# Causal attention stage: values products two items at a time, V's bias and gate moved off TensorE

### What does this kernel compute?

```python
xn = (x - mu) / jnp.sqrt(var + 1e-06) * ln_g + ln_b
qkv = xn @ w_qkv.T + b_qkv                      # q, k, v
scores = jnp.einsum('bhqd,bhkd->bhqk', q, k) * scale
scores = jnp.where(causal[None, None], scores, -jnp.inf)
probs = jax.nn.softmax(scores / TEMP, axis=-1)
gate = jax.nn.sigmoid(xn @ w_ent.T + b_ent)
gate = jnp.clip(gate, 0.1, 2.0)[:, None, None, :, 0]
probs = probs * gate
out = jnp.einsum('bhqk,bhkd->bhqd', probs, v)
out = out.transpose(0, 2, 1, 3).reshape(b, s, h)
return (out @ w_out.T + b_out) * 0.1
```

### What was edited?

- Values products (L813) are issued for two items in a row, in the third beat of each odd item, for the items three and two before it (`AV_LAG` 2); `pf` gets a fourth buffer. This is every eighth beat: 6, 14, 22, ... 94.
- The slots of the shared products are moved so that none falls on these beats: `M1` from 6 to 7, `PJ`, `AT`, `V`, `OT` and `M0` by one beat here and there.
- L778 and the three pieces of the bias are gone. The bias comes as a tile `bv` spread over all 128 partitions, and VectorE adds it when it reads the values out of `psM` (one instruction per slot). The gate's column is made in the four slots of the first group only.
- ScalarE's exponential is taken in these four slots, with the gate's bias; the three gate instructions of VectorE run once per batch on 8 columns, at beats 55 to 57. GpSimd multiplies `vx[0]` (in place) and `vx[1]` (from `vst`) by the gate, 128x1024 elements each, after beat 64 of a step with `hg` 1 and after beat 10 of one with `hg` 0; ScalarE's copy L477 is gone.

```diff
-AV_LAG, AV_BEAT = 1, 2
-RING = 3
+AV_LAG, AV_BEAT = 2, 2
+RING = 4
...
-        M1_SLOT = 6
+        M1_SLOT = 7
         XT_SLOT = (9, 12, 15, 18)
-        PJ_SLOT = {0: (21, 27, 33, 39), 1: (9, 15, 21, 27)}
-        AT_SLOT = (48, 51, 54, 57)
+        PJ_SLOT = {0: (23, 28, 33, 39), 1: (9, 15, 20, 26)}
+        AT_SLOT = (48, 51, 55, 58)
         Y_SLOT = (66, 71, 76, 81)
-        V_SLOT = (36, 41, 46, 51, 65, 70, 75, 80)
-        OT_SLOT = {0: {45: 3, 60: 0, 86: 1, 89: 2}, 1: {33: 3, 56: 0, 62: 1, 85: 2}}
-        M0_SLOT = {0: 63, 1: 59}
+        V_SLOT = (36, 41, 47, 52, 65, 71, 76, 81)
+        GATE_SLOT, VX0_SLOT, VX1_SLOT = 55, 64, 10
+        OT_SLOT = {0: {45: 3, 61: 0, 87: 1, 90: 2}, 1: {32: 3, 55: 0, 61: 1, 85: 2}}
+        M0_SLOT = {0: 63, 1: 58}
...
+                    if f["vals"] and n == VX0_SLOT:
+
+                        need(pool, v_gate, 3 * (b + 2))
+                        need(pool, v_sum, 8 * (b + 1) + 4)
+                        pool.tensor_tensor(vx[0][:, :, :, 0:HD], vx[0][:, :, :, 0:HD],
+                                           gate[:, 3, :].unsqueeze(2).unsqueeze(3).to_broadcast([P, NT, HG, HD]),
+                                           ALU.mult).then_inc(vx_ok[0], 1)
+                    if f["main"] and hg == 0 and n == VX1_SLOT:
+
+                        need(pool, v_sum, 8 * (b + 1))
+                        need(pool, av, ITEMS * u)
+                        pool.tensor_tensor(vx[1][:, :, :, 0:HD], vst[:].rearrange("p t (h d) -> p t h d", d=HD),
+                                           gate[:, 3, :].unsqueeze(2).unsqueeze(3).to_broadcast([P, NT, HG, HD]),
+                                           ALU.mult).then_inc(vx_ok[1], 1)
...
-                    if f["main"] and hg == 0 and n == 8:
-
-                        need(act, av, ITEMS * u)
-                        need(act, v_gated, 8 * (b + 1))
-                        act.activation(vx[1][:, :, :, 0:HD], vst[:].rearrange("p t (h d) -> p t h d", d=HD), ACT.Copy)\
-                            .then_inc(v_cp, 1)
...
                         if g == 0:
                             need(v, av, ITEMS * u)
-                            v.tensor_tensor(vx[0][:, 2 * t:2 * t + 2, :, 0:HD], src.rearrange("p t (h d) -> p t h d", d=HD),
-                                            gate[:, 3, :].unsqueeze(2).unsqueeze(3).to_broadcast([P, 2, HG, HD]),
-                                            ALU.mult).then_inc(v_gated, 1)
+                            v.tensor_tensor(vx[0][:, 2 * t:2 * t + 2, :, 0:HD], vs.rearrange("p t (h d) -> p t h d", d=HD),
+                                            bv[:, 0, :].rearrange("p (h d) -> p h d", d=HD).unsqueeze(1).to_broadcast([P, 2, HG, HD]),
+                                            ALU.add).then_inc(v_sum, 1)
...
-                        for c in range(PARTS):
-                            pe.matmul(o, ones_row[:], bvp[:, c, g, :], start=c == 0, stop=False)
+                        C = P if g else P + 1
                         for kt in range(KT):
-                            last = pe.matmul(o, xnT[:, kt, tok:tok + P], wv[:, kt, g, :], start=False, stop=kt == KT - 1)
+                            last = pe.matmul(psM[:, C * part:C * part + C], xnT[:, kt, tok:tok + P], wv[:, kt, g, 0:C],
+                                             start=kt == 0, stop=kt == KT - 1)
...
-                    if h == AV_BEAT and (f["main"] if m >= AV_LAG else f["tail"]):
-                        pu, pm = item_back(u, m, AV_LAG)
-                        values(pu, pm, hg if m >= AV_LAG else 1 - hg)
+                    if h == AV_BEAT and m % 2 == 1 and (f["main"] if m > AV_LAG else f["tail"]):
+                        for lag in (AV_LAG + 1, AV_LAG):
+                            pu, pm = item_back(u, m, lag)
+                            values(pu, pm, hg if m > AV_LAG else 1 - hg)
```

More of the change, by code:

```diff
@@ L111, in causal_attention @@
         vst = sb("vst", [P, NT, P])
-        gate = sb("gate", [P, 4, 2])
+        gate = sb("gate", [P, 4, NT])
         m2 = sb("m2", [P, HG, NT, 2])
@@ L147, in causal_attention @@
         v_gate = sem("v_gate")
-        v_clip = sem("v_clip")
-        v_gated = sem("v_gated")
-        v_cp = sem("v_cp")
+        v_sum = sem("v_sum")
+        vx_ok = [sem(f"vx{g}_ok") for g in range(2)]
         pj_ps = sem("pj_ps")
@@ L472, in step @@
                             act.activation(oT[:, c, :], psO[:], ACT.Copy).then_inc(o_cp, 1)
-                    if f["main"] and hg == 0 and n == 8:
-                        need(act, av, ITEMS * u)
-                        need(act, v_gated, 8 * (b + 1))
-                        act.activation(vx[1][:, :, :, 0:HD], vst[:].rearrange("p t (h d) -> p t h d", d=HD), ACT.Copy)\
-                            .then_inc(v_cp, 1)
-                    if f["vals"] and n - 2 in V_SLOT:
-                        k = V_SLOT.index(n - 2)
[L481 to L486, removed]
+                    if f["vals"] and n - 2 in V_SLOT[0:4]:
+                        k = V_SLOT.index(n - 2)
+                        need(act, v_ps, 8 * (b + 1) + k + 1)
+                        need(act, v_gate, 3 * (b + 1))
+                        need(act, bias_ok, 1)
+                        act.activation(gate[:, 0, 2 * k:2 * k + 2], psM[:, 0:2 * (P + 1)].rearrange("p (t c) -> p t c", t=2)[:, :, P], ACT.Exp, bias=bg[:, 0:1],
+                                       scale=-1.0).then_inc(gate_exp, 1)
                     if f["pre"] and n - 1 in XT_SLOT:
@@ L653, in step @@
                         k = V_SLOT.index(n - 2)
-                        e = 8 * (b + 1) + k
-                        need(v, gate_exp, e + 1)
-                        need(v, v_gated, e)
-                        v.tensor_scalar(gate[:, 1, :], gate[:, 0, :], 1.0, None, ALU.add).then_inc(v_gate, 1)
-                        need(v, v_gate, 2 * e + 1)
-                        v.reciprocal(gate[:, 2, :], gate[:, 1, :]).then_inc(v_gate, 1)
-                    if f["vals"] and n - 3 in V_SLOT:
-                        k = V_SLOT.index(n - 3)
-                        e = 8 * (b + 1) + k
-                        g, t = divmod(k, 4)
-                        need(v, v_gate, 2 * e + 2)
-                        v.tensor_scalar(gate[:, 3, :], gate[:, 2, :], 0.1, 2.0, ALU.max, ALU.min).then_inc(v_clip, 1)
-                        need(v, v_clip, e + 1)
-                        src = psM[:, 0:2 * (P + 1)].rearrange("p (t c) -> p t c", t=2)[:, :, 0:P]
+                        g, t = divmod(k, 4)
@@ new lines, in step @@
+                    if f["vals"] and 0 <= n - GATE_SLOT < 3:
+                        e = 3 * (b + 1) + n - GATE_SLOT
+                        need(v, v_gate, e)
+                        if n == GATE_SLOT:
+                            need(v, gate_exp, 4 * (b + 2))
+                            need(v, vx_ok[1], b + 1)
+                            v.tensor_scalar(gate[:, 1, :], gate[:, 0, :], 1.0, None, ALU.add).then_inc(v_gate, 1)
+                        elif n == GATE_SLOT + 1:
+                            v.reciprocal(gate[:, 2, :], gate[:, 1, :]).then_inc(v_gate, 1)
+                        else:
+                            v.tensor_scalar(gate[:, 3, :], gate[:, 2, :], 0.1, 2.0, ALU.max, ALU.min).then_inc(v_gate, 1)
@@ L735, in _ @@
             pe.wait_ge(consts, 11)
-            pe.wait_ge(consts_v, 6)
+            pe.wait_ge(consts_v, 5)
             def step(b, hg, mid):
@@ L808, in values @@
                     if pm == 0 and g == 0:
-                        need(pe, v_gated, 8 * b + 4)
+                        need(pe, vx_ok[0], b + 1)
                     if pm == 0 and g == 1:
-                        need(pe, v_cp, b + 1)
+                        need(pe, vx_ok[1], b + 1)
                     for h in range(4):
```

41 lines of the change are left out of this document (18 added, 23 removed).

### Where does the old version spend its time?

The page is one execution under the profiler, slowest core; times in us unless marked ns, Lnnn a source line. Parts: engine busy times, 40 slices in busy tenths (PEclk is TensorE's granted clock), DMA queues, the critical chain, the costliest instruction groups (busy, mean ns, idle before and its releaser), DMA issues. The chain is left out here.

```text
span 2772.2 us, 49225 instructions
## 1 busy us (share of the span) xinstructions
PE 2487.2 (90%) x16171; PEld 1361.9 (49%) x16171; DVE 1835.0 (66%) x4416; ACT 1498.3 (54%) x3327; POOL 613.6 (22%) x547
## 2 busy tenths in 40 slices
PE   1799999999999989999998499999999987999992
PEld 0444454444444445445553266666666654455451
DVE  3677777777776777777671366676666873467674
ACT  1056665665656647666567155666655223555551
POOL 3000020120301202112021222222122135354513
PEclk8689999999999999999999699999999998999996
DMA  3624442534243434424220300000000002233413
GB/s 90 91 52 66 79 80 53 101 63 79 64 70 79 64 63 94 75 44 86 47 52 21 114 16 9 16 16 9 16 14 10 1 10 95 84 81 80 94 41 84
DMA packets 125774, 159.64 MB, mean 58 GB/s; under 512 B 22792, under 2 KB 83509, under 8 KB 125416
## 3 DMA queue, kind: packets, MB, share of 16 engines
q1 hardware_dynamic: 116296, 141.53, 25.0%
q0 software_dynamic: 9216, 14.78, 2.7%
HBM read 105.05 MB, written 61.74 MB: 60 GB/s over the span
## 5 line engine op out<-in xcount | busy, mean ns | idle before, releaser
L621 DVE TENSOR_REDUCE m<-psS 128x1 f32<-128x512 f32 (+3 forms) x1536 | 809.4, 550 | 368.5 <-PE psS L834 287.4
L532 ACT ACTIVATE pf<-psT 128x512 f32<-128x512 f32 (+3 forms) x1536 | 685.6, 491 | 363.8 <-PE psT L846 250.9
L831 PE MATMUL psS<-ks,qs 96*128 96x512 bf16 (+3 forms) x1536 | 516.6, 341 | 46.3 <-DMA ks<-part_scratch 24.3
L843 PE MATMUL psT<-qs,ks 99*128 99x512 bf16 (+3 forms) x1536 | 500.3, 330 | 10.3 <-ACT pf L532 9.4
L813 PE MATMUL psO<-pf,vx 128*32 128x512 f32 (+3 forms) x3072 | 328.5, 500 | 1.3 <-ACT oT L472 0.6
L831 PEld LDWEIGHTS psS<-ks,qs 96*128 96x128 bf16 x1536 | 153.7, 100 | 292.4 <-DVE m L621 160.5
L1440 POOL TENSOR_TENSOR l_pn<-l_pr,l_rs 128x1024 f32<-128x1024 f32 x64 | 121.4, 1898 | 549.1 <-DVE l_rs L1637 549.1
L834 PE MATMUL psS<-mask_qk,ident_b 128*128 128x128 bf16 x1024 | 230.9, 226 | 0.0
L846 PE MATMUL psT<-mask_kq,ident_b 128*128 128x128 bf16 x1024 | 224.6, 221 | 0.0
L843 PEld LDWEIGHTS psT<-qs,ks 99*128 99x128 bf16 x1536 | 151.5, 99 | 124.8 <-ACT pf L532 49.5
L1408 POOL DMA_INDIRECT chosen_scratch<-h_xb,rowT x128 | 128.4, 1003 | 120.9 <-DVE h_xb L1798 77.1
(11 more groups left out here) (258 smaller groups left out, 4141.0 us busy)
## 6 DMA issues: line engine op xcount, KB each, us to landing
qs<-part_scratch SPq DMA_DIRECT2D x192, 128.0 KB, 6.3
ks<-part_scratch SPq DMA_DIRECT2D x192, 128.0 KB, 6.6
part_scratch<-qp SPq DMA_DIRECT2D x16, 768.0 KB, 3.6
part_scratch<-kp SPq DMA_DIRECT2D x16, 768.0 KB, 5.2
xin<-in_L_attn_x_dram SPq DMA_DIRECT2D x8, 1024.0 KB, 9.9
xres<-in_L_attn_x_dram SPq DMA_DIRECT2D x8, 1024.0 KB, 12.1
x_scratch<-xn SPq DMA_DIRECT2D x32, 256.0 KB, 2.2
l_xu<-x_scratch SPq DMA_DIRECT2D x16, 512.0 KB, 3.9
```

Source lines behind the costliest of these rows:

```text
L532: act.activation(pf[:, m % RING, h, 0:w], psT[:, n % 3, 0:w], ACT.Exp, scale=SCALE).then_inc(ex, 1)
L621: v.tensor_reduce(m2[:, i, j, c:c + 1], psS[:, n % 3, 0:w], AX.X, ALU.max).then_inc(mx, 1)
L831: last = pe.matmul(psS[:, n % 3, 0:w], qs[g1][0:QK_ROWS, i, P * j:P * j + P], ks[g1][0:QK_ROWS, i, a:a + w], start=True, stop=not diag)
L843: last = pe.matmul(psT[:, n % 3, 0:w], ks[hg][:, i, P * j:P * j + P], qs[hg][:, i, a:a + w], start=True, stop=not diag)
```

### What were the times without the change?

| | us |
|---|---|
| median of three runs | 2779.27 |
| the profiled execution's own time | 2773.91 |
| its span, first to last instruction | 2772.2 |
| TensorE busy in the span | 2487.2 (90%) |
| VectorE / ScalarE / GpSimd busy | 1835.0 / 1498.3 / 613.6 |

### What did the forecast say?

TensorE's own work was taken as the bound, then its `psM` waits. 11.8 us a batch, 83 for seven, plus 8 (first step), less 10 (full rings): 81 off 2773.9, 2693; the median 5.4 higher, 2698; range 2660 to 2756.

### Faster or slower?

Faster: a run takes 3.3% less time than it did.

The changed kernel took 2687.88 us in the median (2686.62 to 2691.26, four runs) against 2780.15 for the kernel before in the same runs: a ratio of 0.9671, with a 95% interval of 0.9654 to 0.9687. The forecast was 2698, in a range of 2660 to 2756. The profiled execution of after took 2686.62 us with a span of 2684.9, 87.3 shorter than the span of before.

A forecast was written before the change was run, and what follows sets the result against it.

The forecast's parts named there:

- rival 1: Evacuation by VectorE and ScalarE becomes the bound at once; only 26 us fall, time 2753; chance 0.13.
- A: Window, beats 0 to 72 of the step with `hg` 0: 0.2 us less per batch.
- B: Window, beats 72 to 96 of the step with `hg` 0: 0.6 us less per batch.
- C: Window, beats 0 to 40 of the step with `hg` 1: 2.0 us less per batch.
- A pair's price in waits: After each pair TensorE may wait at a full ring, VectorE and ScalarE being behind: 0.05 per pair, 10 us.
- The new waits that were named: Maxima's transposition at beat 63 waits about 1.1 us for `AO`; `M1` at 7 costs 0.5 in A and C.
- A values part: Each part of a values slot, 0.91 us on TensorE, saves 0.46 without the bias pieces: 7.4 us per batch.
- Waits for `vx` and `vst`: TensorE's waits of 6.0 and 4.8 us go, as `psM` comes free earlier: 1.5 us a batch.
- E: Window, beats 72 to 96 of the step with `hg` 1: 2.6 us less per batch.
- D: Window, beats 40 to 72 of the step with `hg` 1: 7.5 us less per batch, cut to 6.4 for VectorE.
- rival 3: VectorE runs dry at each pair, then TensorE waits 0.55 for a row maximum: slower, 2820 us; chance 0.08.
- The sign that was named against the forecast: L831 waiting for row maxima or L843 for exponentials in most windows would point to rival 1 or rival 3.

The follow-up runs named there:

- lighter row maxima: Changed kernel with each row maximum over half its columns and exponentials scaled by 1/256 (wrong numbers): 2641.21 us with pairs, 2670.11 with single values items.
- single items: Changed kernel with values products issued one item at a time again, all slots and V's bias as changed: 2706.98 us, ratio 0.9742.
- the bias alone: Kernel before with only V's bias and gate taken off TensorE, values items one at a time, all beats as before: 2696.08 us, ratio 0.9701.
- The kernel with the products of zeros: Changed kernel with three one-row products of zeros put back ahead of each values part, without the old gate chain: 2740.23 us, ratio 0.9867.

### Why was the prediction right, and which steps missed?

**What bounds the kernel: right in the loop.** TensorE is busy 92 to 97% of the 14 steps in every kernel, so rival 1 doesn't hold there. Yet most of what the pairs gave back went to VectorE: relieving it brought it back. TensorEngine Tiling (Array Packing) in the Trainium skill (Performance Considerations, PSUM Bottleneck) warns that tiling speeds up TensorE but not the reading out of PSUM, which may become the bottleneck. Here it became no bottleneck in the loop, but waits, most of them for VectorE, took back 10 to 20 of the some 30 us by which busy time fell. That TensorE waits in A, B and C for `AO` only was misread: in B of the kernel before it waits 0.9 us for an exponential. And in the first step rival 1's mechanism does hold after the change:

```profile
76.31:139.04 62.73, 49.23 (x241) 23.72 (x242) 57.97 (x143) 6.32 (x12) 10.55 (x8) 0.88 0.71 110
```

VectorE is busy 57.97 of 62.73 us there, TensorE 49.23, and with lighter row maxima the step took 10 us less.

**The sum came out near by two misses of opposite sign, which is luck.** The profiled executions differ by 87.3 where 81 stood: the first step gave 21.9 instead of 8, and all the rest 65.4 instead of 83 - 10 = 73. By parts of the change: of the 81, some 70 were the bias's (7 x 16 x 0.46 = 51.5, 7 x 1.5 = 10.5 of waits, 8 in the first step) and 11 what pairs and beats leave together. The medians gave 82 and 8. The bias's excess is all in the first step: outside it the bias brought 60.5, where 62 stood.

**The first step: mis-sized.** 8 us were taken with a bound of 14, since the parts were priced as work at a clock of 0.50 that stays. It was 21.9. The clock itself left the lower level for most of the step (0.60 before, 0.88 after, as a mean over it), and no term of the sum had that.

**A pair's saving: right at the upper bound.** 0.20 was taken between 0 and 0.22, and the timeline shows 0.23 for 512 columns. L813 over the whole stage, after:

```profile
L813 PE MATMUL psO<-pf,vx 128*32 128x512 f32 (+3 forms) x3072 | 287.8, 492 | 0.0
```

It was 328.5 before, so 40.7 less, 0.21 for each of 192 pairs. The rule of the Trainium skill that only a change of mode drains the engine (TensorEngine Tiling (Array Packing); Tiling Modes, Key Properties) agrees: the second group of a pair pays nothing.

**A pair's price in waits: mis-sized.** 10 us were allowed, 0.05 for each pair, for full rings. On the new beats idle rises by 15.2 over 168 pairs, 0.09 each. The rings are 6.3 of it: waits for row maxima 8.6 where single items had 2.1, waits for exponentials 9.9 where they had 10.1 (these came with the new beats; they are 5.5 on the old ones). What was missing is the wait at beat 58 of the `hg` 1 step, 6.1 us in seven times, which no step of the prediction named: it looked for `AO` at 63 and not at 58, where the maxima's transposition also follows a chunk by three beats, now with a pair ahead.

**The new waits that were named: right.** 1.11 us at beat 63 (1.1 worked out), 0.4 at beat 9 where 0.5 stood, and 0.3 left of the values parts' wait for `AO`.

**A values part: a little less.** 0.41 of the 0.46; the part keeps 0.50 us, between the two bounds of 0.43 and 0.55 but not the 0.43 to 0.45 that was to show it.

**Waits for `vx` and `vst`: half wrong.** `vx` is gone; `vst` is still waited for by a chunk's transposition, 4.7 us in six waits, 4.8 in seven before. With the bias alone, on the old beats, no such wait is left; the new beats, with the last values slot at 81 and the chunk still at 85, bring it back, and with the chunk at 88 it is gone again.

**By window:** A missed by 1.3 (1.1 longer, where 0.2 shorter was worked out), E by 2.0; B, C and D came within 0.4. D did so partly by luck: it was cut from 7.5 to 6.4 because VectorE would need 23.7 us there; VectorE is busy 21.39 of 25.65, and TensorE's largest wait in D is the 0.9 at beat 58, which wasn't in the sum. In E TensorE is busy 1.1 us less than before and idle 0.5 more; its stop that "issue" names is as long as before, up to 3.5 us.

**GpSimd: right that it is hidden.** Its multiplications took 1.90 us, where 2.6 was estimated, and nothing waited for them:

```profile
L430 POOL TENSOR_TENSOR vx<-vx,gate x8: 1896/1897/1899, 113.8 to 1268.3; 128x1024 f32<-128x1024 f32 x8
```

**Starved rings (rival 3).** Pairs and new beats without the bias's part are slower by 10.7 us, rival 3's direction, but by other waits: those for row maxima are 8.4 us of the 93.4 idle. The sign that was named against the forecast, waits of L831 or L843 in most windows, does show in A, B and E of the batch above (1.1 and 0.4, 1.0, 0.4 us); the kernel before had such waits in A, B and C (0.2, 0.9, 0.3), so the sign told little without a size.

### What carries over to other kernels?

Price a saving on the bound engine and the waits that a burst makes as two sums: here about 40 us less work became 8 to 19 less time, and only a lighter VectorE brought the whole of it in the loop. After a change of the order, list the waits again and move the largest; that brought 28 us on top of the change, and as much to single items, so it was not the pairs' own loss that it won back. Look at the granted clock of every stage before pricing work in it, since the clock may change with the work that leaves.

### What did the runs show of the hardware?

With one-row products among its matmuls TensorE stayed at the lower of its two levels, 1.2 GHz, while it was busy nearly all the time. The kernel with the products of zeros, from 104 us on:

```profile
104.00:120.00 16.00, 15.83 (x70) 9.84 (x69) 9.49 (x24) 0.61 (x3) 0.00 (x0) 0.50 0.89 120
```

and after, without them:

```profile
104.00:120.00 16.00, 13.16 (x75) 7.20 (x73) 16.00 (x46) 0.79 (x3) 1.90 (x1) 0.89 0.91 127
```

The engine with the larger busy share had the lower clock. The share is no plain measure of work: in after VectorE is busy all 16.00 us of that window, and TensorE's waits there, 2.6 us, are all for row maxima. TensorE: Matmul & The Clock Gate in the Trainium skill (Part 1: The HAM clock gate) puts the level down to how busy the engine has recently been; these rows differ, and the measurement decides. What is shown is that the products go with the long stay at 0.50: it is there with them and without the gate chain, and shorter without them and with the chain. What makes the clock fall at 122 us where they are left out stays open. In the later steps of the kernel before the same products are there too, and its stretch of 14 steps has 0.99.
